# LRN pixels on VectorE, and ScalarE alternating evictions and LayerNorm pixels, in the last thirteen steps of a two-layer metaformer kernel

## Chip, cores and metric

The kernel runs on one core of one Trainium2 chip. The metric is the device time of one execution in microseconds. Five engines work side by side, each with an instruction queue of its own and tied to the others by semaphores: TensorE (PE, matmuls), VectorE (DVE), ScalarE (ACT), GpSimd (POOL) and SyncE (SP, which here only issues DMAs). TensorE's clock has two levels, 1.2 and 2.4 GHz; the profile shows the level granted as a share of the higher one.

## Reference

The input is x of 16 images, 96 channels, 96 x 96 pixels. Two layers follow, each with a mixing block and an FFN:

```
# layer 0
x = x + L0_conv(ln_c(x))       # 3x3 patches against 512 stored vectors, argmax, small MLP, fold
t = to_tokens(x)
t = t + L0_ffn(ln_t(t))        # 96 -> 384 -> 96, operands rounded to fp8 e5m2, ReLU between
# layer 1
x = x + lrn(ln_c(x))           # lrn(x) = x / (2 + 1e-4 * box5x5(sum_c x^2)) ** 0.75
t = to_tokens(x)
t = t + L1_ffn(ln_t(t))        # the same form, other weights
```

Seen from one pixel, layer 1's mixing block is an affine map: x3 = alpha * x2 + beta, with alpha and beta from that pixel's mean, its sum of squares and the box sum of its neighbours. The LayerNorm ahead of FFN 1 is affine too: scale * x3 + bias, rounded to fp8.

## The kernel before

**Tiles and steps.** An image is cut into 8 tiles of 128 patches; a patch is 3 x 3 pixels of 96 channels, so a tile is 128 partitions x 9 pixels x 96 channels. There are NT = 128 tiles. A software pipeline runs over steps k = −4 to 140: in step k each part of the work handles another tile, k + PARTS[part]. `fs`, `f1`, `f2`, `f3` are the parts of layer 0's convolution; `back` (k) normalizes a tile for FFN 0 and makes its hidden units, `tail` (k − 1) makes FFN 0's outputs, `root2` (k − 2) the statistics of layer 1, `columns` (k − 10) copies a tile's alpha, beta, scale and bias columns, `pre` (k − 11) makes LRN and LayerNorm pixels for FFN 1, `rear` (k − 12) runs FFN 1's matmuls, `rtail` (k − 13) adds its bias and residual and stores the tile. Box sums need a whole image, therefore `pre` runs eight tiles and more behind. From k = 128 on no tile is left for `back` and the parts ahead of it; step 128 still has `tail`, steps 128 and 129 `root2`, step 129 the last image's window sums and step 130 its LRN factors; steps 128 to 138 have `pre`, 128 to 139 `rear`, to 140 `rtail`.

**FFN units.** An FFN's work on a tile is 11 units, each filling one PSUM bank and emptied by ScalarE: nine hidden units (three groups of 128 hidden channels by column blocks of 512, 512 and 128 tokens; `fill` on TensorE, L392, and `take` on ScalarE, L552) and two output units (15 and 12 matmuls with K = 128 parts accumulated, L400, taken out by L552 too). Each FFN has two banks, used in turn. After each three hidden units VectorE adds the bias and applies ReLU (`relu`, L884), and after nine it rounds all of them to e5m2 (`round_up`, L892); the output units wait for this. The FFN's input is normalized pixel by pixel on ScalarE into an fp8 tile (`norm`, L585), which a DMA on SyncE's queue transposes (`turn`, L334) ahead of the first hidden unit.

**Order around the change.** Each engine's order is written out by hand in its `body(k)`. On ScalarE, in a step with `pre` and `rear` alone: LRN pixels 0 to 3 (`lrn_pixels`, L598), the nine evictions of tile k − 12, then LRN pixels 4 to 8 interleaved with the nine LayerNorm pixels of tile k − 11 (`norm1`), then the two output evictions. A program queue is followed strictly, so the output matmuls of a tile stand ahead of the next tile's first hidden unit on TensorE. On VectorE a step with `root2` runs the root chain (`pixel_roots`) at its beginning, the three `relu` and the `round_up` after it, and the statistics and `moments` of the tile in `tail` around these. On POOL: the copy of a tile's columns (L1097), FFN 0's residual (L1090) in step 128, FFN 1's bias (`ffn_bias`, L1085), the last image's window parts in step 129 (L1112 to L1134), FFN 1's residual (`ffn_output`, L1090). On SyncE: the store of tile k − 13, which waits for that residual, and behind it `turn` of tile k − 11.

Semaphores of the change: `cols_ready` counts copied columns, `x3_ready` counts half tiles of LRN pixels (after pixel 4 and after pixel 8), `x4_ready` counts tiles of FFN 1 that are through their residual, so that their x3 buffer (one of four) is free. "Paired statistics", in the kernel already, are the `bn_stats` that take two pixels at once (L795).

Of the kernel before, what the change touches and what calls it, by code (L numbers as in the profile page):

```python
# [35 lines left out]
J = K * K  # L36
# [6 lines left out]
HC = HID // P  # L43
# [5 lines left out]
G = 3  # L49
GW = J // G * P  # L50
XA = 5
# [12 lines left out]
RING = 16  # L64
XT = 4
# [40 lines left out]
def wait_past(eng, sem, value):  # L106

    if value > 0:
        eng.wait_ge(sem, value)
# [7 lines left out]
def build(nc, x_tok, x_chan, wm_in, wi1_in, wi1r_in, wi2_in, wl1_in, wl2_in, wconv_in, bmlp_in, ffn_in, shift_in,  # L117
          ident_in, iota_in, row_in, table, out):
    NT = x_tok.shape[0]
    NI = NT // SLOTS  # L120
    ctx = ExitStack()
    with ctx:
        def sb(name, shape, dt=F32):
            return ctx.enter_context(nc.sbuf_tensor(name, shape, dt))

        def sem(name):
            return ctx.enter_context(nc.semaphore(name))
# [74 lines left out]
        x2 = sb("x2", [P, RING, J, C])  # L202
        x3 = sb("x3", [P, XT, J, C])
        x4 = [sb(f"x4_{i}", [P, J, C]) for i in range(2)]
        cols = [sb(f"cols_{i}", [P, 4, J]) for i in range(2)]
# [32 lines left out]
        ffn0, ffn1 = Ffn("ffn0", 0, 4), Ffn("ffn1", 1, 6)  # L238
# [28 lines left out]
        cols_ready, x3_ready, x4_ready = sem("tile_columns_ready"), sem("x3_ready"), sem("x4_ready")  # L267
# [5 lines left out]
        class Step:  # L273
# [3 lines left out]
            def __init__(self, k):  # L277
                self.k, known, n = k, k, k // SLOTS
                tile = lambda part: k + PARTS[part] if 0 <= k + PARTS[part] < NT else None
                self.fs, self.f1, self.f2, self.f3 = tile("fs"), tile("f1"), tile("f2"), tile("f3")  # L280
                self.back, self.tail = tile("back"), tile("tail")
                self.root2, self.columns = tile("root2"), tile("columns")
                self.pre, self.rear, self.rtail = tile("pre"), tile("rear"), tile("rtail")

                self.pre3, self.rtail3 = (known + PARTS["pre"]) % XT, (known + PARTS["rtail"]) % XT
                self.p = known % 2
                self.tail_p, self.back_p, self.rear_p = ((known + PARTS[x]) % 2 for x in ("tail", "back", "rear"))
                self.q = 1 - self.p
                self.stats = k + 4 if any(0 <= known + PARTS[x] < NT for x in ("fs", "f3", "tail")) else None
                self.moments = k + 3 if any(0 <= known + PARTS[x] < NT for x in ("f1", "back", "root2")) else None  # L290

                self.windows = n - 1 if known % SLOTS == 1 and self.root2 is not None else None
                self.lrn = n - 1 if known % SLOTS == 2 and 0 <= known - 1 + PARTS["root2"] < NT else None
                self.root2_image = n - (0 if known % SLOTS >= 2 else 1)
                self.root2_slot, self.columns_slot = ((known + PARTS[x]) % SLOTS for x in ("root2", "columns"))
                self.columns_image = n - (1 if known % SLOTS >= 2 else 2)
# [253 lines left out]
        def _(act):  # L550
            def copy(dst, src):
                return nc.scalar.activation(dst, src, ACT.Copy)  # L552
# [6 lines left out]
            for q in range(2):  # L559
                copy(wc[0:LH + q, q, 0:5 * C], banks[0:LH + q, 1 + 2 * q, 0:5 * C])  # L560
                last = copy(wc[0:LH + q, q, 5 * C:J * C], banks[0:LH + q, 2 + 2 * q, 0:4 * C])
# [27 lines left out]

            def lrn_pixels(k, j0, j1):  # L590

                if k.pre is None:
                    return
                if j0 == 0:
                    act.wait_ge(cols_ready, k.pre + 1)
                    wait_past(act, x4_ready, k.pre - XT + 1)
                for j in range(j0, j1):
                    last = nc.scalar.activation(x3[:, k.pre3, j, :], x2[:, k.pre & RING - 1][:, j, :],  # L598
                                                ACT.Identity, bias=cols[k.q][:, 1, j:j + 1],
                                                scale=cols[k.q][:, 0, j:j + 1])  # L600
                if j1 in (XA, J):
                    last.then_inc(x3_ready, 1)
# [19 lines left out]
            def body(k):  # L622
                def take_hidden(ffn, tile, first, units):
                    if tile is not None:
                        take(ffn, tile, k.back_p if ffn is ffn0 else k.rear_p, first, units)

                def take_out(ffn, tile, parity, u):
                    if tile is not None:
                        take(ffn, tile, parity, HC * G + u, 1)

                lrn_pixels(k, 0, 3)
                take_out(ffn0, k.tail, k.tail_p, 0)
                lrn_pixels(k, 3, 4)
                take_hidden(ffn1, k.rear, 0, 2)
                if k.f3 is not None:
                    act.wait_ge(inp_turned, k.f3 + 1)
                    copy(inpT[:, :], ps_a[0:D1, 0:P]).then_inc(inpT_ready, 1)
                take_hidden(ffn1, k.rear, 2, 2)
                take_out(ffn0, k.tail, k.tail_p, 1)
                if k.f2 is not None:  # L640
                    act.wait_ge(win_turned, k.f2 + 1)
                    copy(winT[0:C, :], ps_a[0:C, 0:P]).then_inc(winT_ready, 1)
                if k.f3 is not None:
                    act.wait_ge(z1_made, k.f3 + 1)
                    nc.scalar.activation(h[:].rearrange("c m p -> c (m p)"), ps_b[0:C, 0:M1 * P], ACT.Relu,
                                         scale=1.0 - LEAK).then_inc(h_ready, 1)
                take_hidden(ffn1, k.rear, 4, 1)
                norm0(k, 0, 5)
                take_hidden(ffn1, k.rear, 5, 1)
                if k.f3 is not None:  # L650
                    act.wait_ge(z2_made, k.f3 + 1)
                    nc.scalar.activation(vcs[:, :], ps_a[0:C, 0:P], ACT.Tanh,
                                         bias=bmlp[:, 0:1]).then_inc(vcs_ready, 1)
                norm0(k, 5, 7)
                take_hidden(ffn1, k.rear, 6, 1)
                norm0(k, 7, 8)
                take_hidden(ffn1, k.rear, 7, 1)
                if k.f3 is not None:
                    act.wait_ge(z3_made, k.f3 + 1)
                    for q in range(2):  # L660
                        last = nc.scalar.activation(h1[0:LH, q, :], ps_b[0:LH, q * P:(q + 1) * P], ACT.Relu,  # L661
                                                    bias=bmlp[0:LH, 1 + q:2 + q])
                    last.then_inc(h1_ready, 1)
                norm0(k, 8, J)
                take_hidden(ffn1, k.rear, 8, 1)
                lrn_pixels(k, 4, XA)
                norm1(k, 0, 1)
                lrn_pixels(k, XA, 6)
                norm1(k, 1, 3)
                lrn_pixels(k, 6, 8)  # L670
                norm1(k, 3, 4)
                take_hidden(ffn0, k.back, 0, 2)
                lrn_pixels(k, 8, J)
                take_hidden(ffn0, k.back, 2, 3)
                norm1(k, 4, XA)
                norm1(k, XA, 6)
                take_hidden(ffn0, k.back, 5, 4)
                norm1(k, 6, J)
                take_out(ffn1, k.rear, k.rear_p, 0)
                take_out(ffn1, k.rear, k.rear_p, 1)  # L680

            steps(body)


        @block.vector
        def _(dve):
# [16 lines left out]
            for operand in (*xc, wcT, winT, w1q):  # L703
                last = nc.vector.memset(operand[C:P], 0.0)
# [20 lines left out]
            for q in range(V // P):  # L725
                last = nc.vector.tensor_scalar(wsq[:, q, :], wm[:, q, :], wsum[:, 1, q:q + 1], None, ALU.mult)
# [4 lines left out]
            for q in range(V // P):  # L731
                last = nc.vector.tensor_scalar(wtab[:, q, C:2 * C], wsq[:, q, :], wsum[:, 3, q:q + 1], None, ALU.add)
# [170 lines left out]
            def lrn_columns(n, pre):  # L903
# [42 lines left out]
                                               op1=ALU.mult).then_inc(lrn_ready, 1)  # L946
                yield

            def run(between, count=None):

                while count != 0 and next(between, "end") != "end":
                    count = None if count is None else count - 1

            def body(k):
                roots_of = pixel_roots(k) if k.moments is not None else iter(())
                factors = lrn_columns(k.lrn, k.pre) if k.lrn is not None else iter(())
                last = None
# [7 lines left out]
                def token_stats(j0, j1, between=iter(())):  # L965
# [3 lines left out]
                        return group_stats(1, xt[:, k.fs & XT - 1], k, j0, j1, between)  # L969
                    return last  # L970

                def root_links(n):

                    for _ in range(n):
                        run(roots_of, 1)
                        run(factors, 1)
# [17 lines left out]
                last = token_stats(2, 3, factors)  # L994
# [15 lines left out]
                last = token_stats(3, PAIRS, factors)  # L1010
                if k.tail is not None:
                    last = group_stats(2, x2[:, k.tail & RING - 1], k, 3, PAIRS, factors)
# [6 lines left out]
                if k.f3 is not None:  # L1019
                    last = group_stats(0, x1[k.q], k, 2, PAIRS, iter(()))  # L1020
# [18 lines left out]
                round_up(ffn0, k.back)  # L1039

            steps(body)


# [204 lines left out]
```

## Time and profile before

| | us |
|---|---|
| median of 3 runs (lowest, highest) | 3272.42 (3268.44, 3283.42) |
| the profiled execution | 3280.66 |
| its span in the trace | 3278.9 |
| PE busy / DVE / ACT / POOL in the span | 2780.4 / 2794.3 / 2644.8 / 1521.7 |

The profiled execution took 1.8 us more than the span of its instructions, and lies 8 us above the median of the runs. The busy times are those of 145 steps together; the change touches the last thirteen. In the page's slices each digit covers 82 us, so those steps, which begin at about 3107 us, are in the last three digits. In a timeline a row gives the start, the time to the end of its last instruction, and how many of one kind follow each other; brackets hold the idle time before it and what ended that. The chain of waits is followed back from the last instruction and gives the piece that set the end at each moment.

### The profile page before, as it was taken

What the parts mean: (1) busy time and instruction counts of PE and PEld (TensorE: products, weight loads), DVE (VectorE), ACT (ScalarE), POOL (GpSimd) and SP (SyncE); (2) the same over time, 40 slices, a digit from 0 to 9 for tenths busy, and PEclk for the clock granted to TensorE, in tenths of its full rate; (3) what the DMA queues carried; (4) which work ended last, traced back from release to release, by engine and by line L of the source; (5) the groups of instructions that cost most, each with busy time, mean ns of one, the idle gap of its engine ahead of it and who ended that gap; (6) DMA issues with size and microseconds to landing.
All of it is one profiled execution on the core that took longest, in us unless ns stands there. A gap on an engine that the chain in (4) does not pass through costs nothing.

```text
span 3278.9 us, 53824 instructions
## 1 busy us (share of the span) xinstructions
PE 2780.4 (85%) x15886; PEld 1501.7 (46%) x15886; DVE 2794.3 (85%) x8387; ACT 2644.8 (81%) x7047; POOL 1521.7 (46%) x1415
## 2 busy tenths in 40 slices
PE   5888888989898898889898898888888888888654
PEld 2444444444444454444444444444444444444322
DVE  6888999999989999899989888898888988889631
ACT  0444888989888888889898887888888888888887
POOL 1333454544545454445455454454544544545342
PEclk9999999999999999999999999999999999999855
DMA  3222323232322332232323333323233232332111
GB/s 94 55 55 54 78 67 89 70 84 73 85 69 77 79 84 72 76 80 70 86 71 86 67 78 77 69 70 85 70 84 70 70 86 67 78 78 60 38 45 48
DMA packets 236591, 237.19 MB, mean 72 GB/s; under 512 B 183426, under 2 KB 186764, under 8 KB 236300
## 3 DMA queue, kind: packets, MB, share of 16 engines
q1 hardware_dynamic: 226060, 214.86, 25.9%
q0 software_dynamic: 10240, 18.89, 2.2%
q8 instruction: 129, 2.11, 0.3%
q14 instruction: 162, 1.33, 0.1%
HBM read 134.72 MB, written 57.02 MB: 58 GB/s over the span
## 4 chain that ended last, share of the span: by engine, by line
PE 35%; ACT 19%; DVE 15%; DMA 15%; issue 8%; POOL 6%; SPq 1%; POOLq 0%; DVEq 0%; ACTq 0%
DMA ffn_xT<-ffn_x 14%; PE banks L415 12%; PE banks L392 8%; ACT ffn_hid L552 7%; ACT ffn_x L585 6%; ACT x L598 4%; PE banks L400 3%; DVE pix L806 3%; PE banks L428 3%; DVE pix L795 3%; DVE ffn_hid L884 3%; PE banks L438 2%; POOL x L1090 2%; PE banks L446 2%; PE banks L460 2%
## 5 line engine op out<-in xcount | busy, mean ns | idle before, releaser
L552 ACT ACTIVATE ffn_hid<-banks 128x512 f16<-128x512 f32 (+1 forms) x2304 | 1064.7, 489 | 327.9 <-PE banks L392 293.7
L415 PE MATMUL banks<-wcT,xc 128*128 128x512 f32 x2304 | 1189.1, 607 | 36.2 <-DVE pix L806 18.7
L392 PE MATMUL banks<-ffn_xT,w1q 128*128 128x512 fp8e5 (+1 forms) x2304 | 731.3, 342 | 255.6 <-DMA ffn_xT<-ffn_x 160.2
L806 DVE TENSOR_REDUCE pix<-banks 128x1 f32<-128x512 f32 x1152 | 785.2, 682 | 61.3 <-PE banks L415 59.6
L392 PEld LDWEIGHTS banks<-ffn_xT,w1q 128*128 128x128 bf16 x2304 | 223.2, 99 | 814.5 <-ACT ffn_hid L552 450.2
L1090 POOL TENSOR_TENSOR x<-x,ffn_f 128x864 f32<-128x864 f32 x256 | 486.2, 1899 | 116.3 <-DVE ffn_f L901 114.1
L400 PE MATMUL banks<-w2q,ffn_hid 128*128 128x96 bf16 x6912 | 393.5, 211 | 159.4 <-DVE ffn_hid L892 159.4
L884 DVE TENSOR_SCALAR ffn_hid<-ffn_hid,b1q 128x1152 f16<-128x1152 f16 x768 | 426.0, 555 | 113.3 <-ACT ffn_hid L552 112.5
L415 PEld LDWEIGHTS banks<-wcT,xc 128*128 128x128 f32 x2304 | 408.6, 192 | 246.7 <-issue 173.8
L598 ACT ACTIVATE x<-x,cols 128x96 f32<-128x96 f32 x1152 | 488.2, 460 | 0.0
L400 PEld LDWEIGHTS banks<-w2q,ffn_hid 128*128 128x128 f16 x6912 | 351.4, 101 | 297.4 <-issue 269.1
L585 ACT ACTIVATE ffn_x<-x,cols 128x96 fp8e5<-128x96 f32 x1152 | 476.1, 460 | 4.2
L585 ACT ACTIVATE ffn_x<-x,nb,pix 128x96 fp8e5<-128x96 f32 x1152 | 469.0, 472 | 5.0 <-DVE nb L770 5.0
L1104 POOL COPY img<-pix 128x27 f32<-128x27 f32 x128 | 33.5, 262 | 916.1 <-DVE nb L770 731.8
L460 PE MATMUL banks<-wc,h 128*128 128x480 f32 (+1 forms) x1024 | 402.7, 537 | 2.2 <-ACT h L661 2.2
L795 DVE BATCH_NORM_STATS2 pix<-x 128x6 f32<-128x192 f32 x1280 | 397.0, 355 | 5.5 <-POOL x L1090 1.1
L552 ACT ACTIVATE ffn_y<-banks 128x480 f16<-128x480 f32 (+1 forms) x512 | 255.6, 525 | 132.1 <-PE banks L400 132.1
L1072 POOL TENSOR_TENSOR prod_dot<-xt,wrow 128x864 f32<-128x864 f32 x128 | 258.1, 2017 | 205.6 <-DVE ffn_hid L892 181.2
L892 DVE TENSOR_SCALAR ffn_hid<-ffn_hid 128x3456 uint16<-128x3456 uint16 x256 | 274.7, 1073 | 8.9
L460 PEld LDWEIGHTS banks<-wc,h 128*128 128x128 f32 x1024 | 185.3, 191 | 193.8 <-issue 115.5
L1056 POOL DMA_INDIRECT win<-x_tok_in,xrow x128 | 144.0, 1125 | 244.9 <-DVE xrow L826 244.9
L1085 POOL TENSOR_TENSOR ffn_f<-ffn_y,b2q 128x864 f16<-128x864 f16 x128 | 235.1, 1837 | 33.7 <-ACT ffn_y L552 31.9
(133 smaller groups left out, 3050.5 us busy)
## 6 DMA issues: line engine op xcount, KB each, us to landing
xt<-x_tok_in SPq DMA_DIRECT2D x128, 432.0 KB
xc<-x_chan_in SPq DMA_DIRECT2D x128, 432.0 KB
out_tok<-x SPq DMA_DIRECT2D x128, 432.0 KB
ffn_xT<-ffn_x SPq DMA_TRANSPOSE x256, 2.9
win<-x_tok_in,xrow POOLq DMA_INDIRECT x128, 4.1
wrow<-vector_table,vidx POOLq DMA_INDIRECT x128, 2.7
shift<-shift_in SPq DMA_DIRECT2D x1, 960.0 KB
vector_table<-wtab SPq DMA_DIRECT2D x1, 384.0 KB, 2.9
```

Source lines behind the costliest of these rows:

```text
L392: last = pe.matmul(bank[:, 0:c1 - c0], w1q[:, ffn.layer, c * P:(c + 1) * P], pairs, start=True, stop=True)
L400: last = pe.matmul(bank[:, (j - j0) * C:(j - j0 + 1) * C], ffn.hid[:, c, j * P:(j + 1) * P], w2q[:, ffn.layer, c, :], start=(c == 0), stop ...
L415: last = pe.matmul(ps_score[score_bank(j)], xc[p][:, j, :], wcT[:, :], start=True, stop=True)
L460: last = pe.matmul(bank[:, 0:(j1 - j0) * C], h1[:, q, :], wc[:, q, j0 * C:j1 * C], start=(q == 0), stop=(q == 1))
L552: return nc.scalar.activation(dst, src, ACT.Copy)
L585: last = nc.scalar.activation(ffn.x8[:, j // 2, 0:C, j % 2], x[:, j, :], ACT.Identity, bias=bias_c[:, j:j + 1], scale=scale_c[:, j:j + 1], ...
L598: last = nc.scalar.activation(x3[:, k.pre3, j, :], x2[:, k.pre & RING - 1][:, j, :], ACT.Identity, bias=cols[k.q][:, 1, j:j + 1], scale=co ...
L795: last = nc.vector.bn_stats(pix[k.q][:, 0:3, which, 2 * i:2 * i + 2].rearrange("p f t -> p t f"), two.rearrange("p t c -> p c t"))
L806: nc.vector.tensor_reduce(mx[p][:, j:j + 1], ps_score[score_bank(j)], AX.X, ALU.max).then_inc(score_taken, 1)
L884: nc.vector.tensor_scalar(ffn.hid[:, c, :], ffn.hid[:, c, :], b1q[:, ffn.layer, c:c + 1], 0.0, ALU.add, ALU.max).then_inc(ffn.rounded, 1)
L892: nc.vector.tensor_scalar(bits, bits, TO_E5M2, TO_E5M2, ALU.add, ALU.subtract).then_inc(ffn.hid_ready, 1)
L1090: tt(dst, x, ffn.f[:, :, :], ALU.add).then_inc(ready, 1)
```

## The change

In steps k >= 128 (`k.last`), and only there:

- LRN pixels are made on VectorE: nine `tensor_scalar` per step (multiply by alpha, add beta, both as columns) at the beginning of VectorE's step, ahead of its root chain, with the waits that ScalarE's pixels had and the same two increments of `x3_ready`. ScalarE's `lrn_pixels` returns at once.
- ScalarE's step becomes: both output evictions of FFN 0 (in step 128, where there is such a tile), then eviction u of FFN 1 and LayerNorm pixel u in turn for u = 0 to 8, then FFN 1's two output evictions. In step 139, without `pre`, the evictions stand alone.

TensorE, POOL and SyncE keep their programs.

```diff
+                self.last = k >= NT
...
             def lrn_pixels(k, j0, j1):
 
-                if k.pre is None:
+                if k.pre is None or k.last:
                     return
...
+                if k.last:
+                    take_out(ffn0, k.tail, k.tail_p, 0)
+                    take_out(ffn0, k.tail, k.tail_p, 1)
+                    for u in range(HC * G):
+                        take_hidden(ffn1, k.rear, u, 1)
+                        norm1(k, u, u + 1)
+                    take_out(ffn1, k.rear, k.rear_p, 0)
+                    take_out(ffn1, k.rear, k.rear_p, 1)
+                    return
                 lrn_pixels(k, 0, 3)
...
+            def lrn_pixels(k):
+
+                if k.pre is None:
+                    return
+                dve.wait_ge(cols_ready, k.pre + 1)
+                wait_past(dve, x4_ready, k.pre - XT + 1)
+                for j in range(J):
+                    last = nc.vector.tensor_scalar(x3[:, k.pre3, j, :], x2[:, k.pre & RING - 1][:, j, :],
+                                                   cols[k.q][:, 0, j:j + 1], cols[k.q][:, 1, j:j + 1],
+                                                   ALU.mult, ALU.add)
+                    if j + 1 in (XA, J):
+                        last.then_inc(x3_ready, 1)
...
+                if k.last:
+                    lrn_pixels(k)
```

## Rows read from the trace of the kernel before

**Rows 1.** The page's 40 slices: TensorE's granted clock in tenths of the higher level.
```profile
PEclk9999999999999999999999999999999999999855
```

**Rows 2.** The chain that ended last: start, us, what; transposes of steps 132 and 138.
```profile
3179.30 2.57 DMA ffn_xT<-ffn_x
...
3259.29 2.58 DMA ffn_xT<-ffn_x
```

**Rows 3.** ScalarE's timeline in step 133: first and last evictions, last LayerNorm pixels.
```profile
3182.63 1.26 ACT L552 ACTIVATE ffn_hid<-banks 128x512 f16<-128x512 f32 x3 [1.10 <-PE banks L392]
...
3186.20 1.25 ACT L552 ACTIVATE ffn_hid<-banks 128x512 f16<-128x512 f32 x3 [0.53 <-PE banks L392]
...
3190.72 1.89 ACT L585 ACTIVATE ffn_x<-x,cols 128x96 fp8e5<-128x96 f32 x5
```

**Rows 4.** The same step's timeline on VectorE, TensorE (output matmuls) and POOL.
```profile
3183.92 0.52 DVE L884 TENSOR_SCALAR ffn_hid<-ffn_hid,b1q 128x1152 f16<-128x1152 f16 x1 [8.15 <-ACT ffn_hid L552]
...
3187.49 0.52 DVE L884 TENSOR_SCALAR ffn_hid<-ffn_hid,b1q 128x1152 f16<-128x1152 f16 x1 [1.27 <-ACT ffn_hid L552]
3188.05 1.06 DVE L892 TENSOR_SCALAR ffn_hid<-ffn_hid 128x3456 uint16<-128x3456 uint16 x1
...
3189.25 2.32 PE L400 MATMUL banks<-w2q,ffn_hid 128*128 128x96 bf16 x27 [2.11 <-DVE ffn_hid L892]
...
3180.18 1.81 POOL L1085 TENSOR_TENSOR ffn_f<-ffn_y,b2q 128x864 f16<-128x864 f16 x1 [0.56 <-ACT ffn_y L552]
3182.14 1.82 POOL L1090 TENSOR_TENSOR x<-x,ffn_f 128x864 f32<-128x864 f32 x1
3192.74 0.21 POOL L1097 COPY cols<-cols_i 128x36 f32<-128x36 f32 x1 [8.78 <-ACT ffn_x L585]
```

**Rows 5.** ScalarE's timeline in step 123: evictions and pixels in turn.
```profile
3005.82 0.60 ACT L552 ACTIVATE ffn_hid<-banks 128x512 f16<-128x512 f32 x1
3006.30 0.48 ACT L585 ACTIVATE ffn_x<-x,nb,pix 128x96 fp8e5<-128x96 f32 x1
3006.66 0.60 ACT L552 ACTIVATE ffn_hid<-banks 128x512 f16<-128x512 f32 x1
...
3008.31 0.28 ACT L552 ACTIVATE ffn_hid<-banks 128x128 f16<-128x128 f32 x1
3008.48 0.46 ACT L598 ACTIVATE x<-x,cols 128x96 f32<-128x96 f32 x1
```

**Rows 6.** The chain that ended last, step 128: a fill right behind output matmuls.
```profile
3110.34 0.96 PE banks L400 x12
3111.30 0.44 PE banks L392
```

**Rows 7.** Line 863 on VectorE, two column operands: count, ns min/median/max.
```profile
L863 DVE TENSOR_SCALAR wnorm<-win,chosen,mix x128: 321/325/335, 64.9 to 3063.4; 128x96 f32<-128x96 f32 x128
```

**Rows 8.** Groups by line and shape, VectorE: busy us, mean ns; one column operand.
```profile
L726 DVE TENSOR_SCALAR wsq<-wm,wsum 128x96 f32<-128x96 f32 x4 | 0.8, 268 | 0.0
```

**Rows 9.** Timeline of step 128: VectorE's rounding and POOL's residual beside it.
```profile
3118.92 1.85 POOL L1090 TENSOR_TENSOR x<-x,ffn_f 128x864 f32<-128x864 f32 x1
...
3119.13 2.56 DVE L892 TENSOR_SCALAR ffn_hid<-ffn_hid 128x3456 uint16<-128x3456 uint16 x1
```

**Rows 10.** Stretches: from:to, length, busy PE, PEld, DVE, ACT, POOL, clock, DMA.
```profile
3124.00:3140.00 16.00, 12.27 (x66) 9.11 (x65) 3.35 (x7) 12.53 (x33) 9.29 (x20) 0.50 0.13 40
...
3182.00:3195.00 13.00, 6.27 (x36) 2.98 (x36) 2.62 (x4) 11.14 (x29) 3.52 (x3) 0.50 0.15 47
```

**Rows 11.** Timelines of steps 129 to 131: VectorE, POOL, and ScalarE's first eviction.
```profile
3124.39 0.17 DVE L770 SCALAR_TENSOR_TENSOR nb<-pix 128x9 f32<-128x9 f32 x1
...
3131.19 0.59 POOL L1134 TENSOR_TENSOR win<-win,row 128x72 f32<-128x72 f32 x1
...
3149.32 2.45 POOL L1090 TENSOR_TENSOR x<-x,ffn_f 128x864 f32<-128x864 f32 x1
...
3155.97 1.26 ACT L552 ACTIVATE ffn_hid<-banks 128x512 f16<-128x512 f32 x3 [1.47 <-PE banks L392]
```

## The prediction

> **What bounds the kernel now.** I read the page first, and of it the rows of slices: the granted TensorE clock is at 9 tenths to the end, then 8, 5, 5 [rows 1]. The change touches steps k = 128 to 140 alone, after the last tile has entered FFN 0; everything before them is the same instruction stream. So only the last two or three slices count, and the span's busy shares say nothing about them. Next I read the chain that ended last, in order of time, over that stretch. It repeats with a fixed period: the transpose of 3179.30 has its sixth successor at 3259.29, that is 13.33 us a period [rows 2]. These are steps 131 to 138, eight of them; step 139 has no pixels left to normalize and stays as it is.
>
> Inside one period the chain is a single file: transpose to first eviction 3.33 us (3179.30 to 3182.63), nine evictions of hidden units on ScalarE until 3187.45, then nine LRN and nine LayerNorm pixels until 3192.61, then the next transpose [rows 2, 3]. So 3.33 + 4.82 + 5.16 + 0.02 = 13.33. ScalarE is on the path for 10 of 13.33 us, and half of the evictions' time is waiting for TensorE, which refills two banks at the low clock.
>
> Beside this file runs a second one that is not late now: after the ninth eviction Vector adds bias and ReLU (3187.49), rounds (3188.05, 1.06), TensorE makes the 27 output matmuls (3189.25 to 3191.57), ScalarE takes the two results out after its pixels, and POOL makes two additions of 1.8 us each [rows 3, 4].
>
> **Part 1: LRN pixels leave ScalarE, evictions and LayerNorm pixels alternate.** On ScalarE the pitch (start to next start) of a 512-column eviction followed by a pixel is 3006.30 − 3005.82 = 0.48, of a pixel followed by an eviction 3006.66 − 3006.30 = 0.36, of a 128-column eviction followed by a pixel 0.17 [rows 5]. From the first eviction (T0) to the end of the ninth: 6 x 0.48 + 2 x 0.17 + 8 x 0.36 + 0.28 = 6.38 us. The last pixel ends 0.36 later. The wait for TensorE goes: a bank is full again 0.70 us after its eviction ended (the 0.53 of idle time in [rows 3] and the 0.17 of the eviction that ran before it), and by the pitches the next eviction of that bank now comes 0.77 us after that end at the tightest. That is a thin cover; if it fails, an eviction is late by a tenth or so, 0.5 us a period at most.
>
> Two loops can then set the period. Loop A, through the transpose: 6.38 + 0.36 + 3.35 = 10.09. Loop B, through the outputs: TensorE takes its fills and output matmuls in program order, so the next tile's first fill stands behind the 27 matmuls. From the end of the ninth eviction to the end of the matmuls is 3191.57 − 3187.45 = 4.12 [rows 3, 4]. A fill right behind output matmuls ends 0.44 us after them (3111.30, behind the twelve of 3110.34) [rows 6], plus 0.02 to the eviction: 4.58. The two output evictions are through by then. Loop B is 4.58 + 6.38 = 10.96, the later one, so the outputs are what is late next, and 0.9 us of the ScalarE saving is lost to them. A period gains 13.33 − 10.96 = 2.37, eight gain **19.0 us**.
>
> What could hide in the period: POOL's column copy is released by the last pixel and took 0.21, starting 0.12 after it [rows 3, 4]. Now this lands as the ReLU ends, just ahead of the rounding. Such a meeting is seen in step 128: a rounding that takes 1.06 elsewhere took 2.56, started 0.2 us after an addition of 1.85 had begun on POOL [rows 4, 9]. The copy is there in six of the eight periods; between 0 and 0.21 each, I take 0.1, for the small copy is nearly over: **−0.6** (0 to −1.3). POOL's two additions begin as the outputs are taken and end 3.8 us later, beside the first ReLU of the next tile only, which has 2 us of slack before the second; the store of the finished tile and, behind it on SyncE's queue, the next transpose wait for them, but not before 6.7 us after T0. They cost nothing.
>
> The Trainium skill, "SBUF — State Buffer", section "Who interferes with whom", says that a VectorE instruction in a two-port mode and a GpSimd instruction hold the shared port pair exclusively, and that tensor_scalar between SBUF operands can be such an instruction. The rounding of 2.56 agrees. By this rule the moved pixels themselves would block POOL, which speaks against the change where both are at work at once; the sum by it is in the rival on the passage below.
>
> **Part 2: nine pixels on Vector.** The nearest row has the same shape, type and two column operands: 0.325 us each; with one operand four in a row were busy 0.8 us, 0.2 each [rows 7, 8]. Nine cost between 1.8 and 2.9; I take 2.2, because they overlap as those four do. In the repeated steps they run right after the rounding, while Vector idles some 8 us [rows 4], and end about 3.9 us after the ninth eviction, ahead of the 5.1 at which the first pixel of the next tile wants them: nothing. They wait for tile columns (copied a step ahead) and for a tile stored two steps ahead; queued behind them are only that step's ReLUs.
>
> **Part 3: the passage, steps 128 to 130.** Here ScalarE is not the path. The last image's statistics are: Vector's stats and roots (bias row at 3124.39), POOL's window parts (to 3131.78), window sums on TensorE, the factors on Vector, POOL's two additions (3149.32, 2.45), the store, the transpose, and T0 of step 131 at 3155.97 [rows 11]. Gains: in step 128 both FFN 0 outputs are now taken ahead of FFN 1's evictions, so POOL's additions come some 2 us earlier and the rounding behind them ends about 1.4 earlier. Losses: nine pixels stand ahead of the roots, +2.2 in step 129 (those of step 128 are hidden, as Vector waited there for the outputs anyway); and in step 129 the evictions end sooner, so that the 1.06 rounding falls among POOL's window parts: up to +1.1, where the three ReLUs that fall there now cost a few tenths (the last window part took 0.59). Back again at the end: the rounding of step 130 comes behind POOL's last addition instead of ahead of it, 2.45 becoming about 1.85, −0.6. Sum 2.2 − 1.4 + 1.1 − 0.6 = +1.3, with ends −1 and +4 (pixels at 2.9, and all of them meeting POOL): **−1.5** in gain.
>
> **Sum.** 19.0 − 0.6 − 1.5 = 16.9 us. The profiled execution is 3280.66 us (span 3278.9) and would become 3263.8. It lies 8 us above the median of the runs, 3272.42, and nothing in the drain explains that, so I subtract the same 16.9: **3255.5 us**, −0.52%. Bounds of the terms: period 10.1 (loop A) to 11.5 (thin cover fails) gives 14.6 to 25.8; with the other terms 9.3 to 27.
>
> **Rivals.**
> *The passage costs more.* If every moved pixel meets POOL's window parts and both take turns, some 4 us are lost instead of 1.5 and the time is 3258 to 3260. For: the rounding of 2.56. Against: the row of 0.325 was never longer than 0.335 in 128 executions [rows 7]. By the port rule named above it would be this case.
> *The clock comes back.* The drain runs at 0.50, the lower level of 1.2 GHz [rows 10]. A shorter period is denser; at 2.4 GHz the 27 matmuls and the fill would halve, loop B falls under loop A, and the period becomes about 9.8: another 9 us, 3246. Against: TensorE was busy 12.27 of 16 us in steps 129 to 130 and stayed at 0.50, a larger share than the 6.3 of 10.96 to come [rows 10].
> *Slower: POOL's additions slide under the rounding.* If they start late enough to be running 6.4 us after T0, the last ReLU and the rounding each wait out one of 1.8; loop B is 14.6, eight periods lose 10 and the passage 4: 3286. It decides from a slip of 2.6 us, as by rows they end 3.8 us after T0; I see nothing that delays them so.
> *It does not do what it says*: evictions still wait for TensorE between pixels and the period stays at 12.5: 8 x 0.83 less the 2.1, 3268. The pitches of rows 5 are of just such an alternation with no wait, which speaks against it.
>
> **How the numbers follow.** Forecast (3250 to 3258) 0.60; the passage costs more, or the copy does, 0.22; clock back 0.08; no alternation 0.06; slower 0.04. A difference under 0.5% (16.4 us) is about what a measurement can't tell from none, and my 16.9 stands at that edge; the forecast's own half above it, and the clock, make faster 0.53, same 0.43, slower 0.04. The range leaves out the slower case and the last edge of the no-alternation case, and takes in the clock, the bounds and the scatter of the runs shown (3268 to 3283): 3245 to 3267.
>
> **What would show it.** Right: transposes of steps 131 to 138 some 11 us apart; the chain there goes through output matmuls, a fill and ScalarE, not LRN pixels; ScalarE waits for TensorE only at T0; T0 of step 131 comes within 1 to 3 us of 3156. Wrong: a period near 10.1 (loop A, or a raised clock), or above 11.5; a rounding well over 1.06 in the repeated steps; Vector pixels of 0.5 or more; a passage over 4 us later.

## The result

| | us, or ratio |
|---|---|
| after, median of 15 runs (lowest, highest) | 3256.43 (3247.39, 3271.03) |
| before, median of 15 runs beside them | 3281.76 (3268.44, 3289.19) |
| ratio of after to before, 95% interval | 0.9928 (0.9914 to 0.9942) |
| profiled execution of after, its span | 3256.43, 3254.5 |

The kernel became faster by 0.7%, between 0.6 and 0.9%. The forecast was 3255.5 us, −0.52%. In the trace the last steps are compared from one point on: the transpose for FFN 1 that step 127 issues, up to which both kernels run the same instructions. SyncE's timeline of after has it at 3101.20; the others here are those of steps 130, 131 and 138:

```profile
3101.20 1.20 SPq L336 DMA_TRANSPOSE ffn_xT<-ffn_x  x1
...
3146.76 1.24 SPq L336 DMA_TRANSPOSE ffn_xT<-ffn_x  x1
...
3157.27 1.20 SPq L336 DMA_TRANSPOSE ffn_xT<-ffn_x  x1
...
3233.83 1.20 SPq L336 DMA_TRANSPOSE ffn_xT<-ffn_x  x1
```

From 3157.27 to 3233.83 are seven periods, six of 10.93 or 10.94 us and a last one of 10.97, where [rows 2] had 13.33. From the first of these rows to the end of the span it is 3254.5 − 3101.2 = 153.3 us; in the kernel before the same stretch ran from 3107.05 (its transpose of step 127) to 3278.9, 171.8 us. So the change is worth **18.5 us** in the trace, where 16.9 were forecast. The other 5.9 us between the two spans lie ahead of step 128, where nothing was changed; the experiments come back to that.

One period of after, all engines, in order of time (line numbers of after: L554 evictions, L587 LayerNorm pixels, L895 ReLU, L903 rounding, L967 Vector's LRN pixels, L402 output matmuls, L394 fills, L1111 and L1116 POOL's additions). It answers to [rows 3, 4]:

```profile
3189.38 0.30 ACT L554 ACTIVATE ffn_hid<-banks 128x128 f16<-128x128 f32 x1
3189.53 0.50 ACT L587 ACTIVATE ffn_x<-x,cols 128x96 fp8e5<-128x96 f32 x1
3189.71 0.52 DVE L895 TENSOR_SCALAR ffn_hid<-ffn_hid,b1q 128x1152 f16<-128x1152 f16 x1 [1.68 <-ACT ffn_hid L554]
3190.06 1.20 SPq L336 DMA_TRANSPOSE ffn_xT<-ffn_x  x1
3190.17 0.21 POOL L1123 COPY cols<-cols_i 128x36 f32<-128x36 f32 x1 [2.66 <-ACT ffn_x L587]
3190.27 1.06 DVE L903 TENSOR_SCALAR ffn_hid<-ffn_hid 128x3456 uint16<-128x3456 uint16 x1
3191.24 2.24 DVE L967 TENSOR_SCALAR x<-x,cols 128x96 f32<-128x96 f32 x9
...
3191.48 2.32 PE L402 MATMUL banks<-w2q,ffn_hid 128*128 128x96 bf16 x27 [2.81 <-DVE ffn_hid L903]
...
3193.59 0.63 PE L394 MATMUL banks<-ffn_xT,w1q 128*128 128x512 fp8e5 x1
3193.83 0.49 ACT L554 ACTIVATE ffn_y<-banks 128x384 f16<-128x384 f32 x1 [0.39 <-PE banks L402]
3194.26 0.60 ACT L554 ACTIVATE ffn_hid<-banks 128x512 f16<-128x512 f32 x1
...
3200.31 0.30 ACT L554 ACTIVATE ffn_hid<-banks 128x128 f16<-128x128 f32 x1
```

The ninth eviction ends at 3189.68. The transpose starts 0.4 us later, and yet the next tile's first eviction waits until 3194.26, behind the output matmuls (to 3193.80) and one fill: 4.58 us from eviction to eviction. From there to the end of the ninth (3200.61) it is 6.35. The sum is 10.93. ScalarE no longer waits for TensorE between evictions; it idles between its last pixel and the first output (2.8 us), where before it was busy.

TensorE's clock is where it was, with the shorter period too; the last slices of the page and a stretch of one period (columns as in [rows 10]):

```profile
PEclk9999999999999999999999999999999999999855
```

```profile
3186.00:3197.00 11.00, 6.40 (x36) 3.05 (x36) 4.78 (x13) 7.78 (x22) 4.18 (x4) 0.50 0.18 57
```

The passage, steps 128 to 130, on Vector and POOL; these rows answer to [rows 9, 11]. L781 is the bias that ends the roots, L1148 and L1160 are window parts:

```profile
3112.84 1.06 DVE L903 TENSOR_SCALAR ffn_hid<-ffn_hid 128x3456 uint16<-128x3456 uint16 x1
...
3114.65 2.24 DVE L967 TENSOR_SCALAR x<-x,cols 128x96 f32<-128x96 f32 x9
...
3118.62 0.17 DVE L781 SCALAR_TENSOR_TENSOR nb<-pix 128x9 f32<-128x9 f32 x1
...
3123.78 1.06 DVE L903 TENSOR_SCALAR ffn_hid<-ffn_hid 128x3456 uint16<-128x3456 uint16 x1
3124.75 4.28 DVE L967 TENSOR_SCALAR x<-x,cols 128x96 f32<-128x96 f32 x9
...
3123.10 1.85 POOL L1148 TENSOR_TENSOR row<-row,sq_i 128x24 f32<-128x24 f32 x3
...
3126.82 0.36 POOL L1160 TENSOR_TENSOR win<-win,row 128x72 f32<-128x72 f32 x1
3127.14 1.82 POOL L1116 TENSOR_TENSOR x<-x,ffn_f 128x864 f32<-128x864 f32 x1
...
3144.46 1.85 POOL L1116 TENSOR_TENSOR x<-x,ffn_f 128x864 f32<-128x864 f32 x1
```

Counted from the transpose of step 127, the roots end at 17.6 us, against 3124.56 − 3107.05 = 17.5 before; the window parts at 26.0 against 24.7; the transpose of step 130 starts at 45.6 against 45.2. So the passage lost 0.4 us. Two executions of the kernel before differ by 0.5 us here (45.2 and 45.7, table below), so this is no more than their scatter.

### The profile page after: what moved, and what is told of

Same layout as the page of the kernel before. It is cut to its first block and busy times, and to the rows that moved or that the text cites. A ratio compares the mean times of both kernels' runs of the same rounds, so it can differ in the third digit from the quotient of the medians.

```text
span 3254.5 us, 53824 instructions
## 1 busy us (share of the span) xinstructions
PE 2779.5 (85%) x15886; PEld 1500.5 (46%) x15886; DVE 2819.5 (87%) x8486; ACT 2607.2 (80%) x6948; POOL 1523.7 (47%) x1415
## 5 line engine op out<-in xcount | busy, mean ns | idle before, releaser
L554 ACT ACTIVATE ffn_hid<-banks 128x512 f16<-128x512 f32 (+1 forms) x2304 | 1072.3, 489 | 297.1 <-PE banks L394 261.8
L394 PE MATMUL banks<-ffn_xT,w1q 128*128 128x512 fp8e5 (+1 forms) x2304 | 730.3, 340 | 224.6 <-DMA ffn_xT<-ffn_x 122.0
L394 PEld LDWEIGHTS banks<-ffn_xT,w1q 128*128 128x128 bf16 x2304 | 224.0, 99 | 781.8 <-ACT ffn_hid L554 454.2
L1116 POOL TENSOR_TENSOR x<-x,ffn_f 128x864 f32<-128x864 f32 x256 | 487.6, 1905 | 106.9 <-DVE ffn_f L912 104.7
L402 PE MATMUL banks<-w2q,ffn_hid 128*128 128x96 bf16 x6912 | 392.6, 211 | 163.0 <-DVE ffn_hid L903 163.0
L895 DVE TENSOR_SCALAR ffn_hid<-ffn_hid,b1q 128x1152 f16<-128x1152 f16 x768 | 427.4, 557 | 74.2 <-ACT ffn_hid L554 73.3
L402 PEld LDWEIGHTS banks<-w2q,ffn_hid 128*128 128x128 f16 x6912 | 350.6, 100 | 301.2 <-issue 272.7
L587 ACT ACTIVATE ffn_x<-x,cols 128x96 fp8e5<-128x96 f32 x1152 | 483.9, 462 | 3.9
L587 ACT ACTIVATE ffn_x<-x,nb,pix 128x96 fp8e5<-128x96 f32 x1152 | 468.8, 471 | 4.9 <-DVE nb L781 4.9
L600 ACT ACTIVATE x<-x,cols 128x96 f32<-128x96 f32 x1053 | 447.4, 460 | 0.0
L554 ACT ACTIVATE ffn_y<-banks 128x480 f16<-128x480 f32 (+1 forms) x512 | 256.7, 526 | 174.5 <-PE banks L402 174.5
L903 DVE TENSOR_SCALAR ffn_hid<-ffn_hid 128x3456 uint16<-128x3456 uint16 x256 | 273.1, 1067 | 8.9
L1111 POOL TENSOR_TENSOR ffn_f<-ffn_y,b2q 128x864 f16<-128x864 f16 x128 | 234.9, 1835 | 48.5 <-ACT ffn_y L554 46.8
```

Source lines behind the costliest of these rows:

```text
L394: last = pe.matmul(bank[:, 0:c1 - c0], w1q[:, ffn.layer, c * P:(c + 1) * P], pairs, start=True, stop=True)
L402: last = pe.matmul(bank[:, (j - j0) * C:(j - j0 + 1) * C], ffn.hid[:, c, j * P:(j + 1) * P], w2q[:, ffn.layer, c, :], start=(c == 0), stop ...
L587: last = nc.scalar.activation(ffn.x8[:, j // 2, 0:C, j % 2], x[:, j, :], ACT.Identity, bias=bias_c[:, j:j + 1], scale=scale_c[:, j:j + 1], ...
L895: nc.vector.tensor_scalar(ffn.hid[:, c, :], ffn.hid[:, c, :], b1q[:, ffn.layer, c:c + 1], 0.0, ALU.add, ALU.max).then_inc(ffn.rounded, 1)
L903: nc.vector.tensor_scalar(bits, bits, TO_E5M2, TO_E5M2, ALU.add, ALU.subtract).then_inc(ffn.hid_ready, 1)
L1116: tt(dst, x, ffn.f[:, :, :], ALU.add).then_inc(ready, 1)
```

## The experiments

The table gives the start of the transpose of step 127 ("ahead of it"), the time from there to the transpose of step 130 ("passage"), the period of the repeated steps, and the time from the transpose of step 127 to the end of the span ("rest"). They come from SyncE's timeline and the span of each run; the period is taken from first eviction to first eviction on ScalarE.

| kernel | ahead of it | passage | period | rest | ratio to before (95%) |
|---|---|---|---|---|---|
| before | 3107.1 | 45.2 | 13.33 | 171.8 | |
| before again (e5) | 3114.7 | 45.7 | 13.33 | 172.3 | 0.9999 (0.9981 to 1.0016) |
| after | 3101.2 | 45.6 | 10.93 | 153.3 | 0.9928 (0.9914 to 0.9942) |
| after again (e6) | 3106.8 | 45.6 | 10.93 | 153.3 | 0.9935 (0.9913 to 0.9957) |
| after again (e10) | 3110.8 | 45.6 | 10.93 | 152.9 | 0.9937 (0.9921 to 0.9952) |
| LRN on Vector only (e1) | 3110.2 | 48.1 | 11.40 | 159.5 | 0.9964 (0.9951 to 0.9978) |
| alternation only (e2) | 3113.0 | 42.7 | 11.07 | 151.3 | 0.9946 (0.9926 to 0.9966) |
| change from step 131 on (e3) | 3112.2 | 45.2 | 10.93 | 153.6 | |
| a third of the outputs (e4) | 3110.2 | 45.6 | 10.07 | 145.7 | |
| LayerNorm on Vector too (e7) | 3121.5 | 45.6 | 9.83 | 144.6 | |
| the same, with e2's passage (e8) | 3108.2 | 42.7 | 10.22 | 144.2 | 0.9928 (0.9900 to 0.9955) |
| pixels shared (e9) | 3120.5 | 42.7 | 9.21 | 136.5 | 0.9913 (0.9885 to 0.9941) |

**e1, the first half of the change alone.** ScalarE's step keeps its old order, without LRN pixels.

```diff
-                if k.last:
-                    take_out(ffn0, k.tail, k.tail_p, 0)
...
-                    return
                 lrn_pixels(k, 0, 3)
```

> LRN pixels on Vector in steps 128 to 140 as in the change, but ScalarE keeps the order of before: nine evictions, then nine LayerNorm pixels, then the output evictions. Two-loop theory: without alternation the pixels stand behind the evictions, which wait for TensorE again (4.82 us from the first to the end of the ninth), and the loop through the transpose sets the period: 4.82 + 3.2 + 3.35 = 11.4 us, against 10.93 measured with the whole change and 13.33 before; eight periods gain 15.4 us, the kernel is 0.4 to 0.6% faster than before. Rival, that relief of ScalarE alone sets the gain: the period stays at 10.9.

The period is 11.40, as the loop through the transpose had it, 0.47 more than with alternation. ScalarE's timeline shows the reason, the waits for TensorE inside the evictions (0.53) and all nine pixels behind them:

```profile
3196.23 1.26 ACT L554 ACTIVATE ffn_hid<-banks 128x512 f16<-128x512 f32 x3 [1.93 <-PE banks L394]
3198.01 1.26 ACT L554 ACTIVATE ffn_hid<-banks 128x512 f16<-128x512 f32 x3 [0.53 <-PE banks L394]
3199.80 1.26 ACT L554 ACTIVATE ffn_hid<-banks 128x512 f16<-128x512 f32 x3 [0.53 <-PE banks L394]
3200.95 3.32 ACT L587 ACTIVATE ffn_x<-x,cols 128x96 fp8e5<-128x96 f32 x9
```

So with the parts taken in this order, 1.93 of the 2.4 us a period come with the pixels' leaving and 0.47 with the alternation. The 1.93 are five of the nine LRN pixels, 0.36 us each and some 0.1 of waiting among them. In the kernel before only these five stood between the evictions and the next transpose; four of the next tile's (the last row here) were made while that transpose ran. ScalarE's timeline of before, step 133:

```profile
3187.36 0.46 ACT L598 ACTIVATE x<-x,cols 128x96 f32<-128x96 f32 x1
...
3188.22 0.45 ACT L598 ACTIVATE x<-x,cols 128x96 f32<-128x96 f32 x1
...
3189.29 0.81 ACT L598 ACTIVATE x<-x,cols 128x96 f32<-128x96 f32 x2
...
3190.36 0.45 ACT L598 ACTIVATE x<-x,cols 128x96 f32<-128x96 f32 x1
...
3193.33 1.53 ACT L598 ACTIVATE x<-x,cols 128x96 f32<-128x96 f32 x4
```

The passage of e1 is 2.9 us longer than before. The roots end 1.7 us later, as Vector's pixels stand ahead of them, and the window parts lose another 1.2. FFN 0's outputs are still taken late, so nothing is given back. The ratio, 0.9964, is just short of the 0.4 to 0.6% expected; its interval reaches into them.

**e2, the second half alone.** LRN pixels stay on ScalarE, between its last LayerNorm pixel and the output evictions.

```diff
-                if k.pre is None or k.last:
+                if k.pre is None:
...
+                    if k.k == NT:
+                        lrn_pixels(k, 0, XA)
+                        lrn_pixels(k, XA, J)
...
                     for u in range(HC * G):
                         take_hidden(ffn1, k.rear, u, 1)
                         norm1(k, u, u + 1)
+                    lrn_pixels(Step(k.k + 1), 0, XA)
+                    lrn_pixels(Step(k.k + 1), XA, J)
                     take_out(ffn1, k.rear, k.rear_p, 0)
...
-                if k.last:
-                    lrn_pixels(k)
```

> Evictions and LayerNorm pixels alternate as in the change, but the LRN pixels stay on ScalarE: those of the next tile stand between the last LayerNorm pixel and the output evictions (in step 128 also those of its own tile at its beginning). Two-loop theory: ScalarE idles some 3 us there, since the outputs come 3.2 us after the ninth eviction, and nine pixels take 3.2, so the output loop grows by 0.5 us at most: period 10.9 to 11.5, gain of eight periods 15 to 19 us, and the passage loses nothing to Vector pixels. Rival, that the move to Vector is what counts: the pixels come onto the path, period 13 to 14, no gain.

The period is 11.07, within 0.14 of the whole change: the nine pixels fill the gap in which ScalarE idles for the outputs. The first output is taken right behind them.

```profile
3198.82 0.51 ACT L587 ACTIVATE ffn_x<-x,cols 128x96 fp8e5<-128x96 f32 x1
3199.18 3.35 ACT L600 ACTIVATE x<-x,cols 128x96 f32<-128x96 f32 x9
3202.39 0.58 ACT L554 ACTIVATE ffn_y<-banks 128x480 f16<-128x480 f32 x1
```

And the passage is 2.5 us shorter than before: the rounding of step 128 takes 1.06 us in place of 2.56 and no pixels stand ahead of the roots, so that these end 1.9 us earlier, and POOL's last two additions take 1.81 and 1.85 in place of 2.07 and 2.45. In all this kernel's rest is 2.0 us shorter than that of the whole change. The ratios, 0.9946 and 0.9928, have overlapping intervals and don't tell the two apart; the traces do. The move to Vector is not needed for the gain: the alternation and a place for the pixels off the loop give it too.

**e3, the change from step 131 on.**

```diff
-                self.last = k >= NT
+                self.last = k >= NT + 3
...
                 dve.wait_ge(cols_ready, k.pre + 1)
+                if k.k == NT + 3:
+                    dve.wait_ge(ffn1.x8_ready, k.pre)
```

> The whole change, but from step 131 on only (the passage, steps 128 to 130, as before; one wait of Vector on the LayerNorm pixels of step 130 is added for order). My account of the passage: the change costs there as much as it gives, so from the transpose of step 127 to that of step 131 it takes 58.9 us as before instead of 56.1 with the change, of which the first period's own gain of 2.4 is a part; net of it the first eviction of step 131 comes 48.9 us after the transpose of step 127, against 49.3 with the change. Period 10.93. Rival, that the passage itself gains from the change: 1 us or more later than with the change.

The transposes of steps 127 and 130 in this run:

```profile
3112.19 1.20 SPq L336 DMA_TRANSPOSE ffn_xT<-ffn_x  x1
...
3157.34 1.72 SPq L336 DMA_TRANSPOSE ffn_xT<-ffn_x  x1
```

45.15 us, the 45.2 of before, where the whole change has 45.6; the rest is 153.6 against 153.3. The 58.9 us expected up to the transpose of step 131 were wrong: it is 56.4, near the 56.1 of the change, since step 131 alternates already. Its first eviction comes at 49.6, not at 48.9, because the transpose of step 130 landed 0.7 us later after its issue than in the kernel before (3.70 in place of 2.99); why, no row shows. In sum, what the change does in steps 128 to 130 comes to nothing that counts, in either direction; e1 and e2 show that this is a loss and a gain of two to three microseconds each.

**e4, less work in the output loop.** Two of three partial products of FFN 1's outputs are left out for the last nine tiles.

```diff
-                            for c in range(HC):
+                            parts = 1 if ffn is ffn1 and tile >= NT - 9 else HC
+                            for c in range(parts):
```

> The whole change, with a third of the output matmuls of FFN 1 for the last nine tiles (one of three partial products; two are left out), so 9 in place of 27 and some 1.5 us less on TensorE between the rounding and the next tile's first fill. Two-loop theory: the output loop falls to 9.4 us, under the loop through the transpose, and the period becomes that one's 10.1 us. Rival 1, outputs are not on the path: it stays 10.93. Rival 2, there is no second loop close behind: 9.4.

The period falls from 10.93 to 10.07, so the outputs were on the path, and another bound lies 0.86 us below. Pieces of its chain that ended last (the fills are L394, the output matmuls L403):

```profile
3187.81 0.57 PE banks L403 x5
...
3188.41 0.58 ACT ffn_y L555
...
3189.12 0.60 PE banks L394
```

This chain passes through the eviction of the first output (to 3188.99), which frees the bank of the fill. The transpose, issued at 3186.40 and taking some 2.6 us, lands at the same moment. Which of the two holds the fill, a later period tells, where one transpose took longer; there the chain has:

```profile
3226.68 3.48 DMA ffn_xT<-ffn_x
...
3230.30 0.60 PE banks L394
```

The transpose lands 0.9 us later than the 2.57 or so of the others, and this one period is 10.98, longer by the same 0.9. So the fill waits for the transpose with nothing to spare, and 10.07 is the loop through it (10.09 forecast).

**e5, e6 and e10, the two kernels unchanged.**

> The kernel before against itself. If the stretch ahead of step 128 scatters from execution to execution and nothing else, its ratio to before is 1.000 within 0.0015, its stretch from the transpose of step 127 to the end is 171.8 us again, and the part ahead of that lies somewhere in 3101 to 3113 us.

> The changed kernel once more. In the trace it gained 18.5 us behind the transpose of step 127 (171.8 to 153.4) and the rest ahead of it, where both run the same instructions. If that rest is scatter, the ratio here is near 1 - 18.5/3280 = 0.9944 (0.993 to 0.996); rival, that the change also speeds up the stretch ahead, by 5 us: 0.9928 again, and a front part near 3101.

> The changed kernel beside it on the same chip: behind the transpose of step 127 153.4 us, ratio to before 0.992 to 0.995; with the two measurements so far (0.9928, 0.9935) it tells whether more than the 18.5 us of the trace (0.9944) is gained.

The rest repeats: 172.3 and 171.8 for before, 153.3, 153.3 and 152.9 for after. The part ahead, the same instructions in all kernels of the table, lies anywhere from 3101 to 3121 us (e5 itself, at 3114.7, is already above the 3113 expected), and after's shortest, 3101.2, belongs to the first one profiled. Before against itself gives 0.9999. The three ratios of after, 0.9928, 0.9935 and 0.9937, all lie a little under the 0.9944 of the trace, and the intervals of the second and third hold it, that of the first misses it by 0.0002. Whether a few us more are gained ahead of step 128 stays open; no row shows where. The other kernels speak for scatter: by the rests of their traces e2, e8 and e9 should have 0.9938, 0.9916 and 0.9892, and they measured 0.9946, 0.9928 and 0.9913, a little over and not under, each with the trace's value in its interval.

**e7, LayerNorm pixels on Vector too, from step 131.**

```diff
+            def norm1(k):
...
+                    last = nc.vector.tensor_scalar(ffn1.x8[:, j // 2, 0:C, j % 2], x3[:, k.pre3, j, :],
+                                                   cols[k.q][:, 2, j:j + 1], cols[k.q][:, 3, j:j + 1],
+                                                   ALU.mult, ALU.add, saturate=False)
...
+                if k.own:
+                    norm1(k)
```

> The whole change, and from step 131 on the LayerNorm pixels are made on Vector too, behind its LRN pixels, so that ScalarE only evicts. Two-loop theory: the transpose no longer waits for ScalarE, evictions wait for TensorE again (4.82 us), the output loop sets the period: 4.82 + 4.58 = 9.4 us, in place of 10.93; from the transpose of step 127 to the end 141 us. Rival, that Vector's pixels meet POOL's two additions, take turns with them and hold up the ReLUs or the transpose: 10 to 11.

The period is 9.83, between the 9.4 of the theory and the rival's 10 to 11, and the rest 144.6 in place of 141. The meeting with POOL is there: Vector's LRN pixels take 2.24 us as ever, but the nine behind them 5.39. Seven of these took 0.32 or 0.33 us each, and the two that met POOL's additions 1.93 and 1.86. The rows are from the timelines of Vector, POOL, TensorE and ScalarE:

```profile
3177.72 2.25 DVE L967 TENSOR_SCALAR x<-x,cols 128x96 f32<-128x96 f32 x9
3179.88 5.39 DVE L981 TENSOR_SCALAR ffn_x<-x,cols 128x96 fp8e5<-128x96 f32 x9
3185.19 1.36 DVE L895 TENSOR_SCALAR ffn_hid<-ffn_hid,b1q 128x1152 f16<-128x1152 f16 x3
3186.59 1.06 DVE L903 TENSOR_SCALAR ffn_hid<-ffn_hid 128x3456 uint16<-128x3456 uint16 x1
...
3180.88 1.82 POOL L1126 TENSOR_TENSOR ffn_f<-ffn_y,b2q 128x864 f16<-128x864 f16 x1 [4.95 <-ACT ffn_y L554]
3182.84 1.88 POOL L1131 TENSOR_TENSOR x<-x,ffn_f 128x864 f32<-128x864 f32 x1
...
3180.86 0.82 PE L394 MATMUL banks<-ffn_xT,w1q 128*128 128x512 fp8e5 x2 [0.16 <-ACT ffn_y L554]
...
3180.74 0.60 ACT L554 ACTIVATE ffn_hid<-banks 128x512 f16<-128x512 f32 x1
3181.50 0.77 ACT L554 ACTIVATE ffn_hid<-banks 128x512 f16<-128x512 f32 x2 [0.16 <-PE banks L394]
...
3184.58 1.25 ACT L554 ACTIVATE ffn_hid<-banks 128x512 f16<-128x512 f32 x3 [0.53 <-PE banks L394]
```

But it is the smaller part of what the period lost. The ReLUs, queued behind the pixels, come late by little: the rounding starts 0.76 us after the ninth eviction (3185.83), where the whole change has 0.59. The larger part, 0.27 us, lies in the evictions, which take 5.09 in place of 4.82: the second fill waits until the second output's eviction has freed its bank, and the second eviction waits for that fill. The theory had left this wait out.

**e8 and e9, versions that the runs point to.** e8 takes e2's passage, e7's pixels, and rounds by thirds. e9 is e8, but Vector makes LayerNorm pixels 0 to 3 alone, which mostly fit ahead of POOL's additions, and ScalarE pixels 4 to 8, two behind the third and the sixth eviction and one behind the ninth.

```diff
+                    for c in range(HC):
+                        relu(ffn1, k.rear, c)
+                        round_part(ffn1, k.rear, c)
...
+                        if u % G == G - 1 and k.pre is not None:
+                            j = OWN + 2 * (u // G)
...
+                            norm(ffn1, k.pre, x3[:, k.pre3], cols[k.q][:, 2, :], cols[k.q][:, 3, :], j, min(j + 2, J))
```

> Three things that the runs point to: in steps 128 to 130 LRN pixels stay on ScalarE, ahead of the output evictions, with evictions and LayerNorm pixels in turn; from step 131 on Vector makes LRN and LayerNorm pixels; and there the rounding is done by thirds, each behind its ReLU, so that only one third (0.5 us) follows the last ReLU. Output loop: 4.82 + 4.58 - 0.5 = 8.9 us; the passage 2.5 us shorter than before; from the transpose of step 127 to the end 134 us, 38 less than before, ratio 0.988 to 0.990. Rival, Vector's pixels and POOL's additions take turns: period 10, 0.991.

> As the kernel of e8, but from step 131 on Vector makes only LayerNorm pixels 0 to 3 (they fit ahead of POOL's two additions, of which each held up Vector in e7 and e8), and ScalarE pixels 4 to 8, two behind each third eviction, where it waits 0.5 us for TensorE anyway. Nine evictions then take 5.2 us, the output loop is 5.2 + 4.1 = 9.3 us, the loop through the transpose 8.9; from the transpose of step 127 to the end 137 us, 35 less than before: ratio 0.989. Rival, that POOL's additions hold up the ReLUs now: 10 us, no better than e8 with 144.

e8 missed: 10.22 in place of 8.9. Its evictions take 5.1 us as in e7, and here the meeting with POOL costs more: two ReLUs and two roundings stand between the late pixels and the last ReLU, which starts 1.2 us after the ninth eviction. e9's period and rest came out as forecast, 9.21 and 136.5 us, 35.3 less than before and 16.8 less than after. Vector's four pixels take 1.05 us, and two of ScalarE's stand behind its third eviction:

```profile
3203.43 1.05 DVE L1012 TENSOR_SCALAR ffn_x<-x,cols 128x96 fp8e5<-128x96 f32 x4
...
3205.71 0.82 ACT L589 ACTIVATE ffn_x<-x,cols 128x96 fp8e5<-128x96 f32 x2
```

Its ratio to before is 0.9913, where 0.989 was forecast (its interval holds both); by its interval it is faster than before. That it beats after is shown by the traces' rest; the intervals of the ratios overlap.

## Why the prediction was right

**Which loop bounds.** The step that carried the forecast held to hundredths: loop B, evictions and outputs, 4.58 + 6.38 = 10.96 forecast, 4.58 + 6.35 measured. e4 shows that the outputs were the bound and that loop A lies beneath, 10.07 measured and 10.09 forecast. e1, which makes loop A the later one again, came to its 11.4.

**The pitches.** 0.48, 0.36 and 0.17 of [rows 5] held, and the thin cover of 0.07 us over the bank's refill held: the nine evictions and eight pixels between take 6.35 or 6.36 us in each of the eight periods, with no wait for TensorE among them. So the rival without alternation did not come.

**POOL's column copy against the rounding.** Forecast −0.6 in all, measured nothing: the copy (3190.17, 0.21) lies over the end of the ReLU and the start of the rounding, and these take their 0.52 and 1.06. The store waits for POOL's two additions, but the next transpose did not, as forecast.

**Vector's pixels.** 2.2 forecast, 2.24 measured where POOL is idle; hidden in the repeated steps.

**The passage.** 1.5 lost by forecast (1.3 by its own sum), 0.4 measured, right in its terms and off in two sizes. The rounding of step 128 ended 1.9 us earlier, not 1.4: counted from the transpose of step 127, it ended at 12.7 us in place of 14.6, mostly because it met no addition at all any more (1.06 in place of 2.56), and so the pixels' 2.24 were nearly paid. The rounding among the window parts cost 1.2, where up to 1.1 was forecast (three of them took 1.85 us, before 0.69). At the end 0.6 came back on POOL's residual (2.45 to 1.85), and 0.3 more on the addition ahead of it (2.07 to 1.81 in step 130), which the sum did not have.

**The sum.** 19.2 from the eight periods, less 0.4 in the passage (both counted between first evictions) and 0.2 behind the last period: 18.5 by unrounded numbers, where the forecast had 19.0 − 0.6 − 1.5. The measured −0.7% is more than the −0.52%: 1.6 us of the difference are these sizes (the copy, the passage and the end), the rest lies ahead of step 128 and stays open. That the time itself, 3256.43, came within 1 us of the 3255.5 is luck, though the gain is not: the three runs that the forecast started from had a median of 3272.42, the fifteen beside the change 3281.76, 9.3 us more, and the medians differ by 25.3 us where 16.9 were forecast. The two errors cancel.

**Three readings that were off.** None of them entered the sum. The prediction has nine LRN pixels between the ninth eviction and the transpose; there were five, and four stood behind the outputs (rows under e1). It puts half of the evictions' time down to TensorE; [rows 3] has two waits of 0.53 in 4.82 us, about a fifth. And it has both output evictions through before the first eviction; the second one starts at 3193.83 and ends at 3194.32, so that the first eviction stands right behind it as well as behind the fill (to 3194.22). The two let it go within 0.1 us of each other.

**The rivals.** The clock did not come back (0.50 at 6.40 of 11 us busy). POOL's additions did not slide under the rounding. The passage did not cost 4 us, though its mechanism was there: the nine pixels of step 130's tile took 4.28 in place of 2.24 (1.5 of the 2.0 us more are one pixel, beside the addition that follows POOL's window parts), but by then Vector had time.

**Pixels beside POOL.** What the trace of before could not show, that of after does: 99 pixels on Vector had a median of 323 ns and a longest of 1855. That one started just behind POOL's addition of 3127.14 (1.82 us) and ended within 0.1 us of it (ns, min/median/max):

```profile
L967 DVE TENSOR_SCALAR x<-x,cols x99: 317/323/1855, 3101.7 to 3226.0; 128x96 f32<-128x96 f32 x99
```

The Trainium skill, "SBUF — State Buffer", section "Who interferes with whom", says that of a VectorE instruction in a two-port mode and a GpSimd instruction the first to issue has the shared ports for its whole length, and the other is blocked until then. Here the trace agrees: 1.855 us against the addition's 1.82.

## What to carry to other kernels

In a repeated drain, add up every loop from one eviction to the same one a tile later, and forecast with the longest after the change: here the loop through the transpose became 3.2 us shorter, by five LRN pixels and the waits inside the evictions, yet a period gained 2.4, because the output matmuls stand ahead of the next fill. Count only the work that stands on the loop: nine pixels moved, and five of them had been on it. Before work is moved to another engine, look for an idle gap on its own: the same pixels behind ScalarE's last LayerNorm pixel cost 0.14 us a period, and made the passage 2.9 us shorter than the change did. And where Vector works beside POOL, time it against POOL's instructions: a pixel of 0.33 us that met one of POOL's additions took 1.9.

## What the hardware showed that was not expected

Plain float pixels of 128x96 on Vector are held up by POOL for a whole instruction: 0.323 became 1.855 us, and nine that take 2.24 alone took 4.28; nine of e7's, with fp8 output, took 5.39. And the part of the program ahead of step 128 takes from 3101 to 3121 us with the same instructions, whereas the 153 us behind it repeat within 0.5; a gain of 18 us in the drain is seen in one trace, but takes many runs to be seen in the total.
